# Eight bf16 products of zeros behind each of the first ten groups of the edge sums of a graph network and expert kernel

## The chip, the core and the metric

The kernel runs on one core of one Trainium2 chip, in one launch. The metric is the device time of that launch in microseconds (us): 1712.94 us, the median of three runs (1706.91 to 1715.12). Besides these there is one profiled execution, and every row of the trace comes from it.

## What is computed

Four layers follow one another over 2500 nodes with 256 features, each with a layer norm ahead of it and a residual behind it. The change lies in the first of them, the relational sums over 40000 edges that are sorted by destination.

```python
def _L0_gnn_ref(x, src, dst, etypes, basis, comp, loop_weight, bias_param):
    W = jnp.einsum('rb,bio->rio', comp, basis)
    H = jnp.einsum('ni,rio->nro', x, W)
    msg = H[src, etypes]
    agg = jax.ops.segment_sum(msg, dst, num_segments=N_NODES)
    return agg + x @ loop_weight + bias_param
...
x = x + _L0_gnn_ref(_layernorm(x, axis=-1), src, dst, edge_type_8, ...)
x = x + _L0_ffn_ref(_layernorm(x, axis=-1)[None], ...)[0]    # six experts, two taken, three layers each
x = x + _L1_gnn_ref(_layernorm(x, axis=-1), ...)             # attention over the edges, then a feed-forward
x = x + _L1_ffn_ref(_layernorm(x, axis=-1)[None], ...)[0]    # eight experts, two taken, plus the tokens
```

## The kernel before

**The stages.** `stage_tables` makes a table in DRAM with one row for each node and relation (`table_h`). `stage_sums_experts` then does two things in one stream: it sums the edges' messages (layer 1), and, as soon as a block of nodes has its sums, it runs that block through the experts of layer 2 and the projections that layer 3 wants. `stage_attention` is the second stream, with layers 3 and 4. A further path for graphs with very uneven nodes stands behind a branch and isn't taken here.

**The groups.** The 40000 edges lie in 314 tiles of 128, four tiles to a group, 79 groups. GpSimd gathers a tile's messages by an indirect DMA into a ring of 16 tiles (`hg`, L1147): before the first gather of a group it waits until the group four places earlier has been summed. VectorE makes the one-hot matrices of a group (`windows_of`, L1161). TensorE's `group(i)` multiplies each tile by its one-hot matrix of 42 columns (L1464); even tiles write rows 0 to 41 of the PSUM bank `psG`, odd ones rows 64 to 105, and a product with one column brings over what the last group left at its border (L1462, `follow`). ScalarE then copies the odd half out of PSUM (`odd`, L1398) and VectorE adds the two halves (`halves`, L1213). SyncE stores the sum in DRAM (L1643).

**Beside the first ten groups.** The destination nodes of the edges are also turned from columns to rows, for masks that the second stream reads. That is done in `pair(i)`, two portions for each of the groups 0 to 9: VectorE repeats the nodes (`repeat`, L1168), TensorE transposes them (`turn_nodes`, L1451), VectorE takes the result of the last pair out of PSUM (`take_nodes`, L1174) and makes the masks (L1181 to L1187). `turn_nodes` waits for both `repeat` and `take_nodes`.

**The order of the work.** It is fixed ahead by tables of places (`GROUP0`, `BLOCK0`), sorted into one list for each engine, so no engine reorders anything at run time. VectorE's list has `halves` of group i, then `prepare(i)`, which holds `windows_of(i + 2)`, `repeat` of pair i and `take_nodes` of pair i - 1. A node block has 256 nodes; there are ten. Block 0 needs the sums of the groups 0 to 8: SyncE stores group 8, waits for that store, loads the block's sums (`load_sums`, L1608), and VectorE's `norm(0)` (L1238) reads them. On TensorE, block 0 begins with a turn (L365), the router's layer (`hidden`, L1563) and the first expert layers (`layer`, L1486), with groups in between. `psH` has three banks, which `layer` uses in turn from then on; before that nothing uses it.

**The tile of zeros.** `g.none` (128 x 256, bf16) is zeroed once in `stage_tables` (L640). The second stream opens one PSUM group of each of its ten blocks with a product of its first row (L2389), of the same form as the products that the change adds.

Of the kernel before, what the change touches and what calls it, by code (L numbers as in the profile page):

```python
# [5 lines left out]
P = 128  # L6
# [6 lines left out]
D = 256  # L13
# [384 lines left out]
FIRST_LATER = 10  # L398
TABLES_FROM = NG // NB + 2
BESIDE_FROM = READY_AFTER[0]  # L400


def weights0(d, g):
# [615 lines left out]
def stage_sums_experts(nc, d, g, redo):  # L1019
# [3 lines left out]
    with ExitStack() as ctx:  # L1023
        p = "re0" if redo else "ex0"
# [40 lines left out]
        psH = m.ps("psH", [P, 3, 512])  # L1065
# [53 lines left out]
        def tiles(i):  # L1119
            return range(i * TP, min((i + 1) * TP, TE))  # L1120

        def pair(i):
            return (2 * i, 2 * i + 1) if 0 <= 2 * i < NSG else ()
# [4 lines left out]
        with nc.Block(no_gpsimd_drain=True) as block:  # L1128
# [27 lines left out]
            def _(dve):  # L1156
# [169 lines left out]
                def lowest(b):  # L1326
                    dve.wait_ge(s.mid_ready, b + 1)
                    nc.vector.tensor_tensor(q3[:, 0:B0[b], 2, :], rest[:, 0:B0[b], :], q3[:, 0:B0[b], 1, :], ALU.subtract).then_inc(s.q3_ready, 1)

                def program(_):  # L1330
                    if not redo:
                        for i in range(3):
# [48 lines left out]
            def _(act):  # L1381
# [6 lines left out]
                def root(sd, v, var_ready, std_ready, n, bt):  # L1388
                    act.wait_ge(var_ready, n + 1)
                    nc.scalar.activation(sd[:, 0:bt], v[:, 0:bt, 1], ACT.Sqrt, bias=g.eps[:, 0:1]).then_inc(std_ready, 1)  # L1390

                def program(_):
                    for what, b, e in orders["ACT"]:
                        if what == "odd":
# [50 lines left out]
            def _(pe):  # L1445
                def turn_nodes(n):
                    pe.wait_ge(s.rep_ready, n + 1)
                    pe.wait_ge(s.ab_ready, 1)
                    if n >= 2:
                        pe.wait_ge(s.dT_ready, n // 2 * 2)  # L1450
                    nc.tensor.transpose(psM[:, n % 2 * P:n % 2 * P + P], rep[:, n % 2, :, :].rearrange("p t a -> p (t a)"), g.ident[:, :]).then_inc(s.rep_turned, 1)  # L1451

                def group(i):
                    pe.wait_ge(s.oh_ready, i + 1)
                    if i >= 1:
                        pe.wait_ge(s.part_ready, i)
                    follows = 1 <= i < JOINED_FROM
                    second = i * TP + 1
                    for t in (i * TP, second, i * TP + 3, i * TP + 2) if follows else tiles(i):
                        at = t % 2 * (P // 2)  # L1460
                        if follows and t == i * TP + 2:
                            nc.tensor.matmul(psG[0:1, 0:D], g.follow[0:WG, i - 1:i], part[:, (i - 1) % SUMS, :], start=False, stop=False)  # L1462
                        pe.wait_ge(got[t % RING0], 16 * (t // RING0 + 1))
                        ins = nc.tensor.matmul(psG[at:at + WG, 0:D], oh[:, i % 3, t % TP, :], hg[:, t % RING0, :], start=(t <= second), stop=(t >= tiles(i)[-1] - 1))  # L1464
                    ins.then_inc(s.summed, 1)
                    for n in pair(i):
                        turn_nodes(n)

                def wait_for(what, b, e):

                    if before[what, b, e]:
                        pe.wait_ge(*taken(*before[what, b, e]))
# [66 lines left out]
                def program(_):  # L1539
# [10 lines left out]
                    for what, b, e in orders["PE"]:  # L1550
                        if what == "group":
                            group(b)
# [36 lines left out]
            def _(sp):  # L1589
# [21 lines left out]
                def load_beside(i):  # L1611
                    if i == BESIDE_FROM:
                        for j, w in enumerate((d.wq, d.wk, d.wv)):
                            sp.dma_start(g.wqkv[:, :, j * D:(j + 1) * D], w.rearrange("(k p) o -> p k o", p=P)).then_inc(s.later, 16)
                    if i == BESIDE_FROM + 1:
                        sp.dma_start(d.q3[3 * NP:3 * AGGR, :], g.none[0:WQ, :]).then_inc(s.later, 16)
                        for to, what in small(d, g):
                            sp.dma_start(to, what).then_inc(g.loaded1, 16)

                def program(_):  # L1620
                    if redo:
                        for b in range(NB0):
# [1494 lines left out]
```

## Time and profile before

| what | value |
|---|---|
| median of three runs | 1712.94 us (1706.91 to 1715.12) |
| the profiled execution's own time | 1714.21 us |
| its span, first to last instruction | 1712.7 us |
| TensorE busy | 1504.2 us, 88% of the span |
| VectorE, GpSimd, ScalarE busy | 60%, 45%, 36% |
| mean granted TensorE clock | 0.909 of full speed |

Busy time is what the profiler shows for an engine's own instructions; idle time of an engine that isn't the bottleneck costs nothing. The granted clock is the share of full speed (2.4 GHz) that the chip gave TensorE; a row with 0.50 is a stretch at 1.2 GHz. In a timeline row the columns are the start, the time up to the last end, the engine, the line, what it writes and reads, the shape (rows in * columns of weights, then output rows x elements), how many instructions, and in brackets how long the engine had been idle and what ended that. An f32 product is recorded as two instructions.

### The profile page before, as it was taken

Reading aid. Unit: us, or ns where it says so; the run is one execution under the profiler, and the core shown is the slowest. Engines: PE = TensorE matmul, PEld = TensorE weight load, DVE = VectorE, ACT = ScalarE, POOL = GpSimd, SP = SyncE. Lnnn points to the kernel's source line nnn. Section 1 sums busy time; section 2 is a strip of 40 time slices with the busy share of each in tenths; the row PEclk is TensorE's granted clock in tenths of the full one; section 3 lists DMA queues with packets and bytes.
Section 4 is the critical chain, followed back from the end, with each engine's and each line's share of the span. In section 5 each row is a group of like instructions: output and inputs, shape, how many; then the busy total and the mean of one; then the engine's idle time right before and its main releaser. Section 6 shows DMA issues by size and latency. Waiting matters only on the chain. (4 is left out here: it accounts for less than half of the span.)

```text
span 1712.7 us, 23723 instructions
## 1 busy us (share of the span) xinstructions
PE 1504.2 (88%) x6795; PEld 1013.7 (59%) x6795; DVE 1028.6 (60%) x2542; ACT 615.7 (36%) x1534; POOL 772.8 (45%) x738
## 2 busy tenths in 40 slices
PE   5999777999999999997347799898988989899995
PEld 2554313665566777776233467676766767677685
DVE  5533243335445555555388788787888779797332
ACT  3111001333233443443122345454545445455441
POOL 1100374656654777500487556473736456550000
PEclk9999755999999999999555699999999999999997
DMA  7447454456655566521598965565646565551000
GB/s 251 165 173 243 144 154 126 130 143 184 200 166 149 158 187 182 169 75 47 171 268 262 271 197 164 155 190 155 192 145 190 154 183 164 164 149 40 29 7 8
DMA packets 191572, 270.06 MB, mean 158 GB/s; under 512 B 28295, under 2 KB 156035, under 8 KB 188867
## 3 DMA queue, kind: packets, MB, share of 16 engines
q1 hardware_dynamic: 148419, 144.77, 26.9%
q0 software_dynamic: 43008, 123.61, 25.5%
q8 instruction: 60, 0.98, 0.2%
q14 instruction: 85, 0.70, 0.1%
HBM read 196.22 MB, written 72.06 MB: 157 GB/s over the span
## 5 line engine op out<-in xcount | busy, mean ns | idle before, releaser
L1884 POOL DMA_INDIRECT att_kv<-table_kv,g_srcI x314 | 364.0, 1159 | 239.3 <-issue 179.3
L1147 POOL DMA_INDIRECT ex_hg<-table_h,z_idx x314 | 312.7, 996 | 171.2 <-issue 85.6
L2408 PE MATMUL att_psR<-att_t,g_mw 128*128 128x256 f32 (+1 forms) x640 | 160.6, 397 | 0.0
L2435 PE MATMUL att_psR<-g_mw,att_h 128*128 128x256 f32 x640 | 158.3, 392 | 1.0 <-ACT att_h L2253 1.0
L749 PE MATMUL tab_psH<-e_u,tab_xT 128*128 128x512 f32 x320 | 143.6, 603 | 3.3 <-DVE e_u L530 3.3
L1876 POOL DMA_DIRECT2D table_o<-att_part x59 | 54.2, 918 | 201.2 <-DVE att_part L2003 120.1
L1464 PE MATMUL ex_psG<-ex_hg,ex_oh 128*42 128x256 f32 x628 | 134.8, 431 | 3.5 <-issue 1.9
L2408 PEld LDWEIGHTS att_psR<-att_t,g_mw 128*128 128x128 f32 x640 | 124.4, 204 | 17.2 <-issue 1.4
L2435 PEld LDWEIGHTS att_psR<-g_mw,att_h 128*128 128x128 f32 x640 | 121.7, 195 | 21.6 <-ACT att_h L2253 4.3
L1385 ACT ACTIVATE ex_h<-ex_psH,g_cols 128x256 f32<-128x256 f32 (+1 forms) x240 | 97.2, 464 | 95.5 <-PE ex_psH L1486 94.8
L1213 DVE TENSOR_TENSOR ex_part<-ex_psG,ex_odd 42x256 f32<-42x256 f32 x79 | 32.6, 413 | 146.7 <-ACT ex_odd L1398 146.4
L1486 PE MATMUL ex_psH<-ex_xT,e_experts 128*128 128x256 f32 (+1 forms) x480 | 115.6, 384 | 0.1
L2295 PE MATMUL att_psG<-att_kv,att_oh 128*42 128x264 f32 x628 | 108.8, 430 | 7.7 <-DVE att_kv L1991 7.4
L1904 DVE TENSOR_TENSOR att_kv<-att_kv,att_epb 128x1024 f32<-128x1024 f32 x79 | 96.0, 1215 | 30.1 <-DMA att_kv<-table_kv,g_srcI 22.9
L1499 PE MATMUL ex_psC<-e_experts,ex_h 128*128 128x256 f32 x480 | 114.0, 384 | 0.0
L2278 PE MATMUL att_psE<-g_we,att_eft 128*128 128x64 f32 x316 | 62.6, 331 | 57.9 <-DMA att_eft<-in_eft 57.4
L1486 PE MATMUL ex_psH<-ex_h,e_experts 128*128 128x256 f32 (+1 forms) x480 | 111.6, 377 | 0.0
L2278 PEld LDWEIGHTS att_psE<-g_we,att_eft 128*128 128x128 f32 x316 | 51.0, 230 | 95.4 <-DMA att_eft<-in_eft 74.0
L2099 DVE SCALAR_TENSOR_TENSOR att_acc<-att_psR,att_gate,att_acc 128x256 f32<-128x256 f32 x160 | 69.4, 474 | 59.5 <-PE att_psR L2435 59.5
L749 PEld LDWEIGHTS tab_psH<-e_u,tab_xT 128*128 128x128 f32 x320 | 61.4, 194 | 73.7 <-issue 72.5
L2253 ACT ACTIVATE att_h<-att_psR,g_cols 128x256 f32<-128x256 f32 (+1 forms) x160 | 66.2, 464 | 106.5 <-PE att_psR L2408 106.1
L1991 DVE TENSOR_TENSOR att_kv<-att_kv,att_p 128x1024 f32<-128x1024 f32 x79 | 95.5, 1209 | 9.1 <-ACT att_p L2206 8.9
(308 smaller groups left out, 2541.6 us busy)
## 6 DMA issues: line engine op xcount, KB each, us to landing
table_h<-tab_hs SPq DMA_DIRECT2D x20, 1024.0 KB, 4.0
att_eft<-in_eft SPq DMA_DIRECT2D x158, 64.0 KB
ex_db<-table_dst SPq DMA_DIRECT2D x79, 126.0 KB
table_ohT<-ex_ohT SPq DMA_DIRECT2D x79, 126.0 KB
att_ohT<-table_ohT SPq DMA_DIRECT2D x79, 126.0 KB
table_oh<-ex_oh SPq DMA_DIRECT2D x79, 84.0 KB
att_oh<-table_oh SPq DMA_DIRECT2D x79, 84.0 KB, 3.7
table_kv<-ex_qkv SPq DMA_DIRECT2D x10, 512.0 KB, 4.5
```

The source lines that it names most:

```text
L749: ins = nc.tensor.matmul(psH[:, c % 4, :], xT[:, b % 2, k, q * P:(q + 1) * P], Wr[:, k, j * 512:(j + 1) * 512], start=(k == 0), stop=(k == ...
L1147: nc.gpsimd.indirect_dma_start(hg[:, t % RING0, :], None, d.h[:, :], bass.IndirectOffsetOnAxis(ap=g.idx0[:, t:t + 1], axis=0)).then_inc(go ...
L1385: nc.scalar.activation((h1 if what == "A" else h2)[:, e % 2, o, 0:used(b)], psH[:, n % 3, o * BLK0:o * BLK0 + used(b)], ACT.Relu, bias=vec ...
L1464: ins = nc.tensor.matmul(psG[at:at + WG, 0:D], oh[:, i % 3, t % TP, :], hg[:, t % RING0, :], start=(t <= second), stop=(t >= tiles(i)[-1] ...
L1486: ins = nc.tensor.matmul(psH[:, n % 3, o * BLK0:o * BLK0 + w_], w[:, e, k, o * P:(o + 1) * P], x[:, k, 0:w_], start=(k == 0), stop=(k == D ...
L1499: ins = nc.tensor.matmul(psC[:, e % 2 * BT0 + q, :], h2[:, e % 2, k, q * P:(q + 1) * P], g.w3[:, e, k, :], start=(k == 0), stop=(k == DK - 1))
L1884: nc.gpsimd.indirect_dma_start(kv[:, t % (RINGC * TP), H:H + 2 * D], None, d.kv[:, :], bass.IndirectOffsetOnAxis(ap=g.srcI[:, t:t + 1], ax ...
L1904: nc.vector.tensor_tensor(k, k, epb[:, i % 2, :, :].unsqueeze(2).to_broadcast([P, TP, H, DH]), ALU.add).then_inc(s.added, 1)
L2278: ins = nc.tensor.matmul(psE[:, c * 2 * DH:(c + 1) * 2 * DH], eft[:, i % INS, c * P:(c + 1) * P], g.we[:, :], start=True, stop=True)
L2295: ins = nc.tensor.matmul(psG[at:at + WG, 0:H * VW], oh[:, i % 3, t % TP, :], kv[:, t % (RINGC * TP), 0:H * VW], start=(t <= second), stop= ...
L2408: ins = nc.tensor.matmul(out[:, c * CB:c * CB + used(b)], g.mw1[:, e, k, c * P:(c + 1) * P], t3[:, k, 0:used(b)], start=(k == 0), stop=(k ...
L2435: ins = nc.tensor.matmul(out[:, q * D:(q + 1) * D], h1[:, n % 3, k, q * P:(q + 1) * P], g.mw2[:, e, k, :], start=(k == 0), stop=(k == DK - 1))
```

## The change

Behind the edge products and the transposes of each of the groups 0 to 9, TensorE issues eight more products: one row of zeros (bf16) as 128 columns of weights, and the same row, spread to 512 elements, streamed through them. All eight write the third bank of `psH`; each starts anew, none waits for a semaphore or signals one, and nobody reads the bank before a layer of block 0 overwrites it.

```diff
@@ -398,6 +398,7 @@
 FIRST_LATER = 10
 TABLES_FROM = NG // NB + 2
 BESIDE_FROM = READY_AFTER[0]
+ZEROS_TO, ZEROS = 10, 8
@@ -1465,6 +1466,10 @@
                     ins.then_inc(s.summed, 1)
                     for n in pair(i):
                         turn_nodes(n)
+                    if i < ZEROS_TO:
+                        for _ in range(ZEROS):
+                            nc.tensor.matmul(psH[:, 2, :].rearrange("p (q c) -> p q c", c=D), g.none[0:1, 0:P],
+                                             g.none[0:1, :].unsqueeze(1).to_broadcast([1, 2, D]), start=True, stop=True)
```

In TensorE's list of the changed kernel the products of zeros stand between the transposes of a group and the edge products of the next one. These are the rows of the groups 0 and 1:

```order
74 L1465 MATMUL ex_psG<-ex_hg,ex_oh 42x256 x4
75 L1452 MATMUL ex_psC<-g_ident,ex_rep 128x128 x2
76 L1471 MATMUL ex_psH<-g_none 128x512 x8
77 L1465 MATMUL ex_psG<-ex_hg,ex_oh 42x256 x3
78 L1463 MATMUL ex_psG<-ex_part,g_follow 1x256
79 L1465 MATMUL ex_psG<-ex_hg,ex_oh 42x256
```

Nothing else moves, on TensorE or on another engine; the lines behind the first insertion have numbers higher by one, those behind the second higher by five.

## Rows read from the trace of the kernel before

**Rows 1.** Page, 40 slices of the span: TensorE's granted clock in tenths.
```profile
PEclk9999755999999999999555699999999999999997
```
**Rows 2.** Windows: stretch, its length, busy us of each engine, granted clock, DMA.
```profile
213.30:255.80 42.50, 30.77 (x83) 8.26 (x82) 17.57 (x89) 2.27 (x7) 32.35 (x34) 0.50 0.57 155
...
272.00:281.40 9.40, 9.33 (x26) 2.84 (x26) 4.01 (x20) 0.37 (x2) 5.86 (x6) 0.50 0.62 163
...
288.30:291.80 3.50, 3.50 (x9) 2.87 (x9) 0.42 (x1) 0.37 (x1) 2.54 (x3) 0.50 0.24 63
...
300.00:700.00 400.00, 394.55 (x1853) 265.02 (x1852) 195.06 (x642) 148.69 (x343) 257.39 (x259) 1.00 0.58 168
```
**Rows 3.** Timeline, all engines, from the end of group 1 to group 2.
```profile
209.76 1.08 PE L1464 MATMUL ex_psG<-ex_hg,ex_oh 128*42 128x256 f32 x2
...
210.88 0.37 ACT L1398 COPY ex_odd<-ex_psG 42x256 f32<-42x256 f32 x1 [6.70 <-PE ex_psG L1464]
...
211.28 0.42 DVE L1213 TENSOR_TENSOR ex_part<-ex_psG,ex_odd 42x256 f32<-42x256 f32 x1 [6.28 <-ACT ex_odd L1398]
...
212.13 0.47 DVE L1174 COPY ex_dT<-ex_psC 128x128 f32<-128x128 f32 x2
...
212.75 0.66 PE L1451 MATMUL ex_psC<-g_ident,ex_rep 128*128 128x128 f32 x2 [1.91 <-DVE ex_dT L1174]
...
213.34 1.94 PE L1464 MATMUL ex_psG<-ex_hg,ex_oh 128*42 128x256 f32 x6
```
**Rows 4.** Timeline, TensorE: the rest of group 2, and group 8.
```profile
216.14 1.08 PE L1464 MATMUL ex_psG<-ex_hg,ex_oh 128*42 128x256 f32 x2
219.14 0.66 PE L1451 MATMUL ex_psC<-g_ident,ex_rep 128*128 128x128 f32 x2 [1.92 <-DVE ex_dT L1174]
...
251.82 1.94 PE L1464 MATMUL ex_psG<-ex_hg,ex_oh 128*42 128x256 f32 x6
```
**Rows 5.** Timeline, TensorE: group 1, whose gathers were not all there.
```profile
205.54 1.08 PE L1464 MATMUL ex_psG<-ex_hg,ex_oh 128*42 128x256 f32 x2
206.78 2.11 PE L1464 MATMUL ex_psG<-ex_hg,ex_oh 128*42 128x256 f32 x4 [0.17 <-DMA ex_hg<-table_h,z_idx]
```
**Rows 6.** Timeline, all engines: between group 8 and block 0.
```profile
262.01 0.69 DVE L1238 TENSOR_TENSOR e_x<-e_x,e_u 128x512 f32<-128x512 f32 x1 [5.45 <-DMA e_u<-table_agg]
...
264.80 0.66 PE L1451 MATMUL ex_psC<-g_ident,ex_rep 128*128 128x128 f32 x2 [9.10 <-DVE ex_dT L1174]
...
269.55 0.94 POOL L1147 DMA_INDIRECT ex_hg<-table_h,z_idx  x1 [7.56 <-PE ex_psG L1464]
...
272.62 1.94 PE L1464 MATMUL ex_psG<-ex_hg,ex_oh 128*42 128x256 f32 x6
```
**Rows 7.** One line's instructions: the second stream's product of zeros, ns.
```profile
L2389 PE MATMUL att_psR<-g_none x10: 384/384/385, 982.0 to 1647.0; 1*128 1x512 bf16 x10
```
**Rows 8.** Timeline, TensorE at half clock: products in bf16 and in f32.
```profile
885.16 1.06 PE L2270 MATMUL att_psQ<-att_qw,att_ohT 126*128 126x256 bf16 x4
```
**Rows 9.** Timeline, all engines: the first expert layer, and what follows it.
```profile
288.31 3.74 PE L1486 MATMUL ex_psH<-ex_xT,e_experts 128*128 128x256 f32 x8
...
291.88 0.51 PE L1571 MATMUL ex_psW<-g_rw,ex_rhT 128*128 128x6 f32 x4
```
**Rows 10.** Timeline, TensorE: eight rows in, and what follows.
```profile
1674.08 1.85 PE L2427 MATMUL att_psR<-g_mb,att_gateT 8*128 8x256 f32 x4 [0.54 <-ACT att_gateT L2260]
1675.86 3.78 PE L2435 MATMUL att_psR<-g_mw,att_h 128*128 128x256 f32 x8
```
**Rows 11.** Windows of that place, columns as in rows 2.
```profile
1677.70:1681.10 3.40, 3.40 (x11) 3.01 (x10) 0.87 (x2) 0.00 (x0) 0.00 (x0) 0.50 0.00 0
1681.10:1690.00 8.90, 8.90 (x47) 8.23 (x46) 2.12 (x5) 2.22 (x6) 0.00 (x0) 1.00 0.00 0
```
**Rows 12.** Timeline, TensorE: a group at full clock, first and last products.
```profile
295.88 1.07 PE L1464 MATMUL ex_psG<-ex_hg,ex_oh 128*42 128x256 f32 x6
...
297.40 0.63 PE L1464 MATMUL ex_psG<-ex_hg,ex_oh 128*42 128x256 f32 x2
```

## The prediction, made before the changed kernel had run

> **What bounds the kernel now.** I read the page's slices first. TensorE is granted full speed through most of the span; the first digits under 9, 7, 5, 5, are the slices from about 171 to 300 us (each is a fortieth of 1712.7, 42.8 us), which hold the start of the first stream [rows 1]. The windows of that place show TensorE busy 30.77 of 42.50 us at 0.50 in the groups, busy 9.33 of 9.40 us and still at 0.50 behind the tenth group, and busy 394.55 of 400 us at 1.00 from 300 us on [rows 2]. So from 300 us the first stream is TensorE's, and whatever moves its start moves everything behind it.
>
> Next the timeline of one group. Its products take from 213.34 to 217.22 us (216.14 + 1.08), 3.88 us [rows 3, 4]. How a round closes is seen one group earlier: products end at 210.84, ScalarE copies the odd half at 210.88, VectorE adds the halves at 211.28, makes the next one-hot matrices and repeats the nodes, and takes the last pair out of PSUM from 212.13; the first of those two copies lets TensorE's transposes go at 212.75, after 1.91 us idle, and the next group starts at 213.34 [rows 3]. From transposes to transposes is 219.14 - 212.75 = 6.39 us; from group 2 to group 8 it is (251.82 - 213.34)/6 = 6.41 us [rows 3, 4]. In this loop each engine waits for the one before, and nothing outside it is late: gathers are waited for only in group 1, which lasts from 205.54 to 210.84, 5.30 us instead of 3.88 [rows 3, 5].
>
> Behind group 8 TensorE idles 9.10 us: the sum is stored, loaded back (VectorE waits 5.45 us for that load) and normed, and VectorE comes to the masks only then [rows 6]. GpSimd has by then filled its ring and waits 7.56 us for group 9 to be summed [rows 6]. From 272.0 us TensorE is busy throughout [rows 2].
>
> **The change part by part.** It removes nothing and adds 80 products of 512 columns, one row of bf16 zeros in, eight behind each pair of transposes.
>
> *The price of one.* The trace has the form only at full clock, where one takes 384 ns from start to end [rows 7]; how closely eight follow one another is not shown there. At half clock four bf16 products of 256 columns, 126 rows in, end within 1.06 us: 0.27 us each or less, so that 512 columns cost up to 0.53 us [rows 8]. Eight f32 products of 256 columns, with 128 columns of weights, pass from 288.31 to the next start at 291.88: 3.57 us for eight, 0.446 us each [rows 9], which is 535 clocks at 1.2 GHz. By these rows an f32 product of 256 columns costs about what twice as many bf16 columns do, so one of zeros should stand close to 0.446 us; 512 clocks alone, one for a column, would be 0.427 us. I take 3.5 us for eight, between 8 x 0.427 = 3.4 and 3.57. The outer bounds are half of it, 1.75 us, if the clock were full, and 5.2 us if each had to end before the next: 0.65 us each, as two products that start some 0.43 us apart end after 1.08 us [rows 3]. That a product has only one row in I take to save no time: the eight-row products of the second stream take 1.85 us for four of 256 f32 columns, 0.46 us each, like those with 128 rows [rows 9, 10].
>
> *What hides it.* Nothing in the loop. The products stand behind the transposes, which end TensorE's only wait, and ahead of the next group's products, which wait for nothing then. The queue is in order, so group i + 1 starts 3.5 us later, and with it ScalarE's copy, VectorE's halves and masks, and the next transposes. The 1.91 us that TensorE idles lie ahead of the transposes and can't take the zeros in. The one cover is in group 1: 3.5 us later its gathers are there, so its 5.30 us become 3.88 and 1.4 us come back.
>
> *The pause behind group 8.* The zeros of group 8 stand behind the transposes at 264.80, after the pause [rows 6], so they delay group 9 by their full length; those of group 9 delay group 10 (272.62) in the same way. GpSimd's ring waits for group 9 and is late by as much, with four groups gathered ahead. SyncE and VectorE get no new instruction.
>
> *The clock.* Whether the zeros lift it decides the sign. In this trace a busy TensorE has not been enough: it was busy 9.33 of 9.40 us with groups, transposes and the first turn, and the clock stayed at 0.50; it came up at the end of a stretch (288.3 to 291.8) that was nothing but products with 128 rows in and 128 columns of weights [rows 2]. The row nearest to one row of zeros is the products with eight rows in. They kept TensorE busy for 1.85 us from 1674.08, full products followed without a gap from 1675.86, and the clock was still 0.50 until 1681.10 [rows 10, 11]: more than 5 us of full products, where 3.6 us had done at 288.31. So products that use few rows have brought the clock no nearer, and one row is fewer than eight. I take the clock as 0.50 through all ten groups, as before, and the rise as coming in the first expert layer, later by the same shift. The Trainium skill ("TensorE: Matmul & The Clock Gate", Part 1) says that "the default state is throttled, and activity releases the throttle" and describes the monitor as watching how busy TensorE has been. Read as busy time, zeros would count in full, and the first rival below would be the forecast; the stretch at 272.0 speaks against that reading.
>
> *The sum.* Ten sets of 3.5 us are 35.0 us, less 1.4 us in group 1: +33.6 us. Behind that the first stream is TensorE's, with 5.45 us idle in 400 [rows 2], and the second starts when it ends, so all of it reaches the end. On the profiled execution's own 1714.21 us that is 1747.8 us; on the median, 1.3 us lower, **1746.5 us**, 2.0% slower.
>
> **The rivals.**
>
> *The clock comes up in the groups (faster).* Place: the zeros of the first few groups. A set then costs 1.75 us, 17.5 us for ten, less 1.4. A group at full clock lasts from 295.88 to 298.03, 2.15 us [rows 12], 1.73 less than now, 15.6 us over the groups 1 to 9; ten pairs of transposes of about 0.6 us save half, 3 us; and the 19 us between 272.62 and 291.88, nearly all busy, would save up to 9.5. That is 17.5 - 1.4 - 15.6 - 3 - 9.5 = -12.0 us: 1701 us. It decides in the change's favour once the clock is full for more than about three quarters of the ten groups and the start of block 0 (the two sums are +33.6 and -12.0). For it: the zeros make the longest unbroken stretches of TensorE's work there. Against it: the rows with eight rows in, and the idle 1.9 us of each round.
>
> *The clock flickers.* At full speed half of that time, the time lies in the middle between the two: +10.8 us, 1724 us. For it: in the second stream the clock changes within a few microseconds of mixed work. Against it: the same rows as above.
>
> *The products don't overlap.* At 5.2 us for eight, ten sets cost 52 us, +50.6 with group 1: 1764 us. Against it: the f32 products at half clock follow each other at 0.446 us [rows 9].
>
> *Later idle time takes some back.* TensorE's 5.45 us of idle time in 400 and the like in the second stream are all that there is to take: at most some 6 us, 1740 us. That the zeros aren't issued is excluded, since TensorE's list of the changed kernel holds them.
>
> **How the numbers follow.** Chances: the forecast 0.80, the full clock 0.06, the flicker 0.06, no overlap 0.03, some taken back 0.05. About 0.5%, 8.6 us, is what a measurement of this kernel can tell from no change: the three runs of before lie 8.2 us apart. The forecast's own range: sets of 3.4 to 3.65 us give +32.6 to +35.1 us, and the spread of the runs adds some 4 us on both sides: 1741 to 1752 us. To hold 8 in 10 I reach to 1738 us, which takes in the time taken back, and to 1754 us for longer seams; the full clock, most of the flicker and the products without overlap stay outside. Faster by over 0.5%: the full clock, 0.06. Within 0.5%: what of the flicker stays under 8.6 us and a weaker full clock, 0.04. Slower: 0.90.
>
> **What would show it.** Right: 80 products at L1471, some 0.43 us apart; clock 0.50 through the ten groups and on into block 0; transposes to transposes 9.9 us instead of 6.39, with the same 1.9 us idle; group 8 ending 26.6 us later (eight sets of 3.5 less 1.4) and group 10 starting 33.6 us later; the clock rising in block 0's first expert layer near 325 us; the second stream as long as before. Wrong: granted clock above 0.50 in the groups, or an idle wait that is shorter by the length of the zeros.

## The result, and the profile after

The changed kernel takes 1744.01 us (median of ten runs, 1740.61 to 1746.82); ten runs of the kernel before, the three of above among them, gave 1710.92 us (1703.95 to 1716.31). The ratio is 1.0197, with a 95% interval of 1.0177 to 1.0216: 33.1 us slower. The profiled execution took 1743.6 us, with a span of 1741.8; against the one shown of before (1714.21) that is 29.4 us.

The first fence is the line of the new products in the changed kernel (ns; minimum, median, maximum), the second TensorE's timeline of the first transposes, some of the ten rounds, the pause behind group 8 and the start of block 0. The third has two rows of TensorE's timeline of before, the first transposes and the turn of block 0.

```profile
L1471 PE MATMUL ex_psH<-g_none x80: 374/629/630, 204.2 to 302.6; 1*128 1x512 bf16 x80
```

```profile
203.54 0.69 PE L1452 MATMUL ex_psC<-g_ident,ex_rep 128*128 128x128 f32 x2 [1.15 <-DVE ex_rep L1169]
...
213.48 0.66 PE L1452 MATMUL ex_psC<-g_ident,ex_rep 128*128 128x128 f32 x2 [1.91 <-DVE ex_dT L1175]
214.07 3.59 PE L1471 MATMUL ex_psH<-g_none 1*128 1x512 bf16 x8
217.59 1.94 PE L1465 MATMUL ex_psG<-ex_hg,ex_oh 128*42 128x256 f32 x6
...
223.39 0.42 PE L1452 MATMUL ex_psC<-g_ident,ex_rep 128*128 128x128 f32 x2 [1.91 <-DVE ex_dT L1175]
223.75 2.62 PE L1471 MATMUL ex_psH<-g_none 1*128 1x512 bf16 x8
226.30 1.94 PE L1465 MATMUL ex_psG<-ex_hg,ex_oh 128*42 128x256 f32 x6
...
232.09 0.66 PE L1452 MATMUL ex_psC<-g_ident,ex_rep 128*128 128x128 f32 x2 [1.91 <-DVE ex_dT L1175]
232.69 3.59 PE L1471 MATMUL ex_psH<-g_none 1*128 1x512 bf16 x8
...
278.76 1.08 PE L1465 MATMUL ex_psG<-ex_hg,ex_oh 128*42 128x256 f32 x2
288.61 0.66 PE L1452 MATMUL ex_psC<-g_ident,ex_rep 128*128 128x128 f32 x2 [8.77 <-DVE ex_dT L1175]
289.20 3.59 PE L1471 MATMUL ex_psH<-g_none 1*128 1x512 bf16 x8
...
303.18 1.94 PE L1465 MATMUL ex_psG<-ex_hg,ex_oh 128*42 128x256 f32 x6
...
306.87 0.66 PE L365 MATMUL ex_psW<-g_ident,ex_xn 128*128 128x128 f32 x4
307.90 1.07 PE L1465 MATMUL ex_psG<-ex_hg,ex_oh 128*42 128x256 f32 x6 [0.37 <-issue]
```

```profile
204.92 0.69 PE L1451 MATMUL ex_psC<-g_ident,ex_rep 128*128 128x128 f32 x2 [1.15 <-DVE ex_rep L1168]
...
276.43 1.12 PE L365 MATMUL ex_psW<-g_ident,ex_xn 128*128 128x128 f32 x4
```

What to see: the idle time ahead of the transposes is the 1.91 us of before [rows 3, 4], and the set, the eight products of one group, stands behind it, whole. From its start to the next group's start a set is 217.59 - 214.07 = 3.52 us. From transposes to transposes is 223.39 - 213.48 = 9.91 us, where it was 6.39. One set, at 223.75, is short (2.55 us): there the clock was full for a moment. Behind the pause, which is 8.77 us instead of 9.10 [rows 6], the set of group 8 again stands on the path.

The sum of the profile: the ten sets take 34.2 us by their starts, group 1 takes 3.88 us instead of 5.30 [rows 5] and gives 1.4 back, the pause gives 0.3 back, and shorter transposes, waits and the last group some 0.6. That is 31.8 us. Counted from the first transposes (204.92 before, 203.54 now), the turn of block 0 is 31.8 us late (276.43 before, 306.87 now). From there the profiled pair differs: the clock came up at about 307 us, ahead of block 0's first expert layer, and not, as in the execution before, at about 292 us at that layer's end [rows 2, 9]. So this start of block 0 passed some 6 us faster, and 5 us were lost again later: 1.5 in the rest of the first stream, whose last expert product (`ex_psC<-e_experts`) starts at 805.9 us before and 831.7 now, and 3.3 behind it. The next section shows how far both vary from one execution to the next.

### The profile page after: what moved, and what is told of

It reads as the page before. It is cut to its first block and busy times, and to the rows that moved or that the text cites. A ratio compares the mean times of both kernels' runs of the same rounds, so it can differ in the third digit from the quotient of the medians.

```text
span 1741.8 us, 23883 instructions
## 1 busy us (share of the span) xinstructions
PE 1535.2 (88%) x6875; PEld 1022.9 (59%) x6875; DVE 1029.4 (59%) x2542; ACT 615.2 (35%) x1534; POOL 779.6 (45%) x738
## 5 line engine op out<-in xcount | busy, mean ns | idle before, releaser
L1889 POOL DMA_INDIRECT att_kv<-table_kv,g_srcI x314 | 368.8, 1174 | 239.3 <-issue 181.7
L1465 PE MATMUL ex_psG<-ex_hg,ex_oh 128*42 128x256 f32 x628 | 130.8, 424 | 3.7 <-issue 2.4
L1399 ACT COPY ex_odd<-ex_psG 42x256 f32<-42x256 f32 x79 | 29.1, 368 | 212.5 <-PE ex_psG L1465 212.1
```

The source lines that it names most:

```text
L1889: nc.gpsimd.indirect_dma_start(kv[:, t % (RINGC * TP), H:H + 2 * D], None, d.kv[:, :], bass.IndirectOffsetOnAxis(ap=g.srcI[:, t:t + 1], ax ...
```

## The experiments

Each experiment ran on one chip beside runs of the kernel before; each ratio is to those. "Mean clock" is the granted clock of the stretch from 205 to 300 us, which was 0.54 in both the kernel before and the changed one. Before, that stretch takes in 8 us of block 0 at full clock. From the first transposes to the turn of block 0, the ten groups alone, the clock was 0.50 before and 0.53 in the changed kernel.

**Both kernels in a second execution.** Both are as they were, one execution each.

> The kernel before, unchanged, for a second profile. Theory G (the short stretches at full clock in the ten groups of the changed kernel need no zeros: they come where the groups happen to lie well): a second execution may show one or two of them too, and the clock may rise at the start of block 0 earlier or later than 291.9 us. Rival H (the one-row zeros help to bring them about): again 0.50 without a break from about 192 us to the first expert layer.

> The changed kernel again, for a second profile. Theory A: transposes to transposes 9.9 us in most rounds, sets of 3.5 us, granted clock 0.50 in most of the ten groups; where the short stretches at full clock lie differs from the first profile.

The kernel before took 1702.28 us this time, the changed one 1744.00 us. The window from 205 to 300 us (columns as in rows 2), first of before, then of the changed kernel:

```profile
205.00:300.00 95.00, 67.98 (x227) 26.88 (x227) 37.02 (x178) 13.88 (x34) 62.63 (x65) 0.62 0.53 143
```

```profile
205.00:300.00 95.00, 70.33 (x176) 19.39 (x174) 25.95 (x126) 3.62 (x10) 45.15 (x46) 0.50 0.38 102
```

And the start of block 0 in each, TensorE's timeline, before and changed:

```profile
274.11 1.12 PE L365 MATMUL ex_psW<-g_ident,ex_xn 128*128 128x128 f32 x4
...
284.00 0.51 PE L1571 MATMUL ex_psW<-g_rw,ex_rhT 128*128 128x6 f32 x4
```

```profile
308.26 1.12 PE L365 MATMUL ex_psW<-g_ident,ex_xn 128*128 128x128 f32 x4
...
318.02 0.51 PE L1576 MATMUL ex_psW<-g_rw,ex_rhT 128*128 128x6 f32 x4
```

In the second execution of the changed kernel the clock was 0.50 without a break through all ten groups, so the short stretches at full clock aren't something that one-row zeros bring about each time. And in the second execution of before the clock also came up early in block 0: the turn to the first expert layer's end took 9.9 us (284.00 - 274.11), as 9.8 us in the changed one, against 15.5 us in the first profile of before (291.88 - 276.43). At that place the second pair is 34.0 us apart. The rest of the 41.7 us between these two executions lies in the second stream, which in the four profiles of the two kernels varies by some 10 us; runs of the kernel before alone reach from 1702 to 1721 us.

Neither execution of this pair has full clock in the ten groups, so it gives the cleanest sum. From the first transposes (202.30 us before, 203.32 changed) to the turn of block 0 are 71.8 and 104.9 us, 33.1 us more: ten sets of 3.52 us, less 1.5 in group 1 and 0.6 in the pause.

Theory G is borne out for the rise in block 0, but not for the short stretches: both profiles of before have none in the ten groups, while of the six profiles with products of one or 64 rows, above and below, five have one or two, and only the second of the changed kernel has none. Whether products with few rows help the clock up for a few microseconds stays open.

**Sixteen, and four, products instead of eight.**

```diff
-ZEROS_TO, ZEROS = 10, 8
+ZEROS_TO, ZEROS = 10, 16     # first run
+ZEROS_TO, ZEROS = 10, 4      # second run
```

> Sixteen one-row products of zeros behind each of the ten groups instead of eight. Theory A (a product of zeros costs its length on the path, and with one row in it brings the clock no nearer): a set is 2 x 3.53 = 7.06 us, ten sets 70.6, less 1.4 us in group 1: +69 us, about 1780 us, granted clock 0.50 through nearly all of the ten groups. Rival B (the clock follows how long TensorE is busy, and eight were only too few): TensorE is then busy in more than 0.85 of each round, the clock is full, sets cost 3.5 us and the groups 1.7 us less each: 35 - 1.4 - 15.6 - 3 - 9.5 = +6 us, about 1717 us.

> Four one-row products behind each group instead of eight. Theory A (each product costs its length on the path at half clock): a set is 4 x 0.44 = 1.77 us, ten sets 17.7 us, less some 1.2 us in group 1: +16.5 us over the kernel before, half of what eight cost. Rival E (a set has a fixed cost, such as a change of weights or of PSUM bank, beside the products): the cost would stay well above half of the change's 33 us, at 22 us or more.

Sixteen: 1773.54 us against 1709.53, ratio 1.0351 (1.0300 to 1.0402), +64.0 us by the medians; mean clock 0.52, with TensorE busy 81.53 of the 95 us. Four: 1728.50 against 1708.58, ratio 1.0120 (1.0087 to 1.0152), +19.9 us. So 4, 8 and 16 cost 20, 33 and 64 us, near to a line through nothing at 0.4 us a product; the four lie above it, but their interval (15 to 26 us) holds both the 16.5 us of theory A and the 22 us of the rival with a fixed cost. The profiles speak against a fixed cost in the set: by their starts, four products take 1.81 us (204.56 to 206.37) and sixteen 6.93 (205.24 to 212.17), 0.43 us for each further one and some 0.1 us beside. The rival with busy time (1717 us for sixteen) falls: TensorE was busy 13 us more of this stretch than before (81.53 against 68.28) and the clock stayed where it was.

**All 128 rows.** The place, the number and the columns are those of the change; the products use all rows of the tile of zeros.

```diff
-nc.tensor.matmul(psH[:, 2, :]..., g.none[0:1, 0:P],
-                 g.none[0:1, :].unsqueeze(1).to_broadcast([1, 2, D]), start=True, stop=True)
+nc.tensor.matmul(psH[:, 2, :]..., g.none[:, 0:P],
+                 g.none[:, :].unsqueeze(1).to_broadcast([P, 2, D]), start=True, stop=True)
```

> The same eight products at the same place, with all 128 rows of the tile of zeros in instead of one. Theory A (what counts is how many rows a product uses; one is too few): the clock comes up in the groups, sets cost 1.75 us, and the sum is -12 us if it stays full: 1699 us; it may fall again in the idle 1.9 us of a round and in the pause behind group 8, so anything from 1695 to 1725 us, but granted clock clearly above 0.50 between 205 and 300 us. Rival B (busy time): no difference to the change, about 1744 us, clock 0.50. Rival C (zeros switch nothing, so no number of rows of them helps): about 1744 us as well.

1719.85 us against 1709.53, ratio 1.0043 (1.0015 to 1.0070), +10.3 us by the medians. The window and one round of it, TensorE's timeline:

```profile
205.00:300.00 95.00, 68.08 (x282) 29.53 (x283) 36.34 (x177) 10.08 (x25) 63.15 (x64) 0.86 0.54 143
```

```profile
235.71 0.43 PE L1452 MATMUL ex_psC<-g_ident,ex_rep 128*128 128x128 f32 x2 [2.16 <-DVE ex_dT L1175]
235.98 1.89 PE L1471 MATMUL ex_psH<-g_none 128*128 128x512 bf16 x8
237.80 1.07 PE L1465 MATMUL ex_psG<-ex_hg,ex_oh 128*42 128x256 f32 x6
238.79 0.59 PE L1463 MATMUL ex_psG<-ex_part,g_follow 42*1 42x256 f32 x2
239.31 0.63 PE L1465 MATMUL ex_psG<-ex_hg,ex_oh 128*42 128x256 f32 x2
241.85 0.43 PE L1452 MATMUL ex_psC<-g_ident,ex_rep 128*128 128x128 f32 x2 [1.91 <-DVE ex_dT L1175]
```

With TensorE no busier than before (68.08 of 95 us, against 68.28 before and 70.00 in the changed kernel), the mean clock is 0.86, and 0.83 in the ten groups alone. A set costs 1.82 us and a round 6.14 us. Both rivals fall: zeros do bring the clock up, if they come in by 128 rows. But the time is a loss still, not the 12 us of gain that a full clock was reckoned at. At full clock a round with a set in it (6.14 us) is only 0.25 us shorter than one without it at half clock (6.39), and five of the ten sets met half clock, in whole or in part: by their starts the ten take 25.4 us instead of 17.5. So the turn of block 0 comes 4.5 us later than in the first profile of before, counted from the first transposes (281.39 - 205.37 = 76.02 us against 71.51).

The first stream as a whole doesn't show the 10 us, though. By the start of its last expert product (806.1 us, counted in the same way), it ends 0.3 us earlier than in the first profile of before and 2.9 us later than in the second. The profile loses its time behind that, where nothing was changed: from there to the end of the span it takes 913.4 us, the two of before 906.8 and 900.7. What lengthened this part is not shown.

**64 rows; and 128 rows with one column of weights.** The same edit with `g.none[0:64, ...]`, and with `g.none[:, 0:1]` as weights into one row of the bank.

> Eight products behind each group with 64 rows of zeros in. One row cost 33 us, 128 rows 10 us. If any good number of rows lifts the clock as 128 do: +10 us, granted clock at 1.00 in most of the groups from the second on. If the clock follows how many rows are used, 64 lie between: +15 to +30 us, with the clock at 1.00 in some rounds. If only all rows do: +33 us and 0.50.

> Eight products behind each group with 128 rows of zeros in and one column of weights instead of 128, so that each still streams 512 columns. Theory A1 (rows alone lift the clock): as with 128 columns, +10 us, clock at 1.00 in most of the groups. Rival A2 (rows and columns of weights both count, so that the groups' own products with 42 columns lift it little): one column is as good as nothing, +33 us and the clock at 0.50, as with one row.

64 rows: 1747.74 us against 1708.58, ratio 1.0220 (1.0190 to 1.0249), +39.2 us. 128 rows and one column: 1717.99 us, ratio 1.0059 (1.0040 to 1.0078), +9.4 us. The windows, in this order:

```profile
205.00:300.00 95.00, 70.00 (x180) 19.70 (x179) 27.63 (x134) 3.62 (x10) 46.84 (x47) 0.54 0.38 104
```

```profile
205.00:300.00 95.00, 67.69 (x272) 25.83 (x271) 35.67 (x174) 9.05 (x22) 61.23 (x62) 0.86 0.51 137
```

Half the rows did what one row did, 0.54 (0.53 in the ten groups alone, for both), and one column did what 128 columns did, 0.86 (0.83). The price of 64 rows has an interval of 32 to 43 us, which overlaps that of one row, 30 to 37. Theory A1 holds here; A2, by which columns count too, falls.

**One row, ahead of the transposes.** The loop with the products is moved ahead of the loop with `turn_nodes`; nothing else.

```diff
                     ins.then_inc(s.summed, 1)
+                    if i < ZEROS_TO: ...
                     for n in pair(i):
                         turn_nodes(n)
-                    if i < ZEROS_TO: ...
```

> The same eight one-row products, ahead of the transposes of their group instead of behind them. Theory A (behind the transposes nothing hides them; ahead of them TensorE idles 1.91 us in each round and 9 us behind group 8): the sets of the groups 1 to 7 cost 3.53 - 1.91 = 1.6 us each, that of group 0 3.53 - 1.15 = 2.4 us, that of group 8 nothing, that of group 9 3.53 - 2.75 = 0.8 us: 11.3 + 2.4 + 0.8 = 14.5, less up to 1.4 us in group 1: +13 us, about 1724 us, with the clock at 0.50. Rival D (the products cost by something else than their place in the queue, for example by what they do to PSUM or to the weights): as the change, about 1744 us.

1722.97 us against 1709.53, ratio 1.0078 (1.0052 to 1.0105), +13.4 us. TensorE's timeline of one round:

```profile
224.50 3.59 PE L1469 MATMUL ex_psH<-g_none 1*128 1x512 bf16 x8
228.02 0.69 PE L1452 MATMUL ex_psC<-g_ident,ex_rep 128*128 128x128 f32 x2
228.64 1.94 PE L1465 MATMUL ex_psG<-ex_hg,ex_oh 128*42 128x256 f32 x6
230.51 1.01 PE L1463 MATMUL ex_psG<-ex_part,g_follow 42*1 42x256 f32 x2
231.45 1.08 PE L1465 MATMUL ex_psG<-ex_hg,ex_oh 128*42 128x256 f32 x2
232.46 3.59 PE L1469 MATMUL ex_psH<-g_none 1*128 1x512 bf16 x8
```

The same 80 products cost 20 us less at this place, so it is their place in the queue that cost, and rival D falls. The wait ahead of the transposes is gone from these rows, and a round takes 232.46 - 224.50 = 7.96 us, 1.6 more than before, which is the 3.52 of the set less the 1.91 that were idle.

This run also has the plainest rows against busy time. Four windows in its groups show TensorE busy without a gap for 40 us, and the clock at 0.50:

```profile
225.00:235.00 10.00, 10.00 (x27) 2.84 (x26) 4.78 (x24) 0.37 (x1) 7.58 (x8) 0.50 0.56 146
235.00:245.00 10.00, 10.00 (x27) 2.85 (x27) 3.85 (x20) 0.37 (x1) 7.85 (x8) 0.50 0.51 144
245.00:255.00 10.00, 10.00 (x28) 2.68 (x24) 2.77 (x14) 0.37 (x1) 6.48 (x7) 0.50 0.55 144
255.00:265.00 10.00, 10.00 (x25) 2.69 (x25) 2.98 (x15) 0.74 (x2) 4.33 (x5) 0.50 0.35 91
```

**128 rows, ahead of the transposes.** Both edits together.

> Eight products with 128 rows of zeros in, ahead of the transposes. Theory A (rows count, and the place hides them): with the clock full a set of 1.75 us fits into the idle 1.91 us, a group takes 2.15 + 1.9 + 0.35 = 4.4 us, and the four gathers of a group (1.25 us apart) become the bound at 5.0 us: some 8 x 1.4 = 11 us less in the groups, perhaps some more at the start of block 0: 1690 to 1702 us, granted clock near 1.00 in the groups and 0.50 behind the pause. Rivals B and C (busy time; zeros don't switch): the clock stays at 0.50 and the time is that of the one-row products at this place, about 1724 us.

1700.50 us against 1709.53, ratio 0.9943 (0.9918 to 0.9969): 9 us less than before, at the slow end of the expected stretch. The mean clock is 0.94. In the groups the bound has moved to the gathers; this is TensorE's timeline of one round, with a wait for a gather in it:

```profile
219.33 1.90 PE L1469 MATMUL ex_psH<-g_none 128*128 128x512 bf16 x8
221.30 0.42 PE L1452 MATMUL ex_psC<-g_ident,ex_rep 128*128 128x128 f32 x2
221.66 0.63 PE L1465 MATMUL ex_psG<-ex_hg,ex_oh 128*42 128x256 f32 x4
223.46 0.63 PE L1465 MATMUL ex_psG<-ex_hg,ex_oh 128*42 128x256 f32 x2 [1.17 <-DMA ex_hg<-table_h,z_idx]
```

**The pause filled as well.** 36 products behind group 8, 12 behind group 9, and 12 at the start of the stream, all with 128 rows; in the second run those at the start are left out.

```diff
-                        for _ in range(ZEROS):
+                        for _ in range({8: 36, 9: 12}.get(i, ZEROS)):
```

> Products with 128 rows of zeros in, ahead of the transposes as in the run with eight at that place (9 us less than before), and where TensorE idles longest more of them: 36 behind group 8 (7.8 us at full clock, in a pause of 8.8), 12 behind group 9 (2.6 of 2.75) and 12 at the start of the stream (2.6 of 7). Theory A (the idle time hides them, and the clock then stays full through the pause): group 9 and what follows run at full clock, 1.7 us less for group 9, 0.9 for its set, and the first set is 1.8 us shorter: another 3 to 5 us off, 13 us less than before, about 1697 us. Rival F (the start of block 0 is bound by the load and the norm behind group 8, or the groups by the gathers, so that a full clock there saves nothing more): the same 9 us less, about 1700 us.

> As the run with the pause filled, but without the 12 products at the start of the stream, which there took 5.17 us at half clock and held up TensorE's first real product by about 2 us. Theory: with the groups bound by the gathers after the first few, the start is worth at most those 2 us: the same time as with them or up to 2 us less, 1694 to 1696 us, 0.7 to 0.8% under the kernel before. Rival: the first sets run at half clock again without them, 2 to 3 us more, 1698 us.

With the start: 1695.86 us against 1708.58, ratio 0.9930 (0.9909 to 0.9952), 12.7 us less by the medians. Without it: 1697.39 us against 1707.43, ratio 0.9947 (0.9928 to 0.9965). The pause in the first of the two, TensorE's timeline:

```profile
244.85 7.94 PE L1469 MATMUL ex_psH<-g_none 128*128 128x512 bf16 x36
253.58 0.44 PE L1452 MATMUL ex_psC<-g_ident,ex_rep 128*128 128x128 f32 x2 [0.78 <-DVE ex_dT L1175]
253.95 1.07 PE L1465 MATMUL ex_psG<-ex_hg,ex_oh 128*42 128x256 f32 x6
```

Group 9 begins at full clock here, as theory A has it; at 12.7 us both theories' numbers lie inside the interval (8 to 15 us). Filling the pause doesn't always bring that about: in the profile of the run without the start, the same 36 products left 1.97 us idle behind them, the clock was 0.50 again from 258 to 264 us, and group 9 ran at half clock.

What the products at the start are worth stays open, since the two intervals overlap. The forecast for leaving them out, 0.7 to 0.8% under the kernel before, lies at the edge of the interval (0.35 to 0.72%), and the rival's 1698 us is nearer to the time. The forecast also took from the rows that they hold up TensorE's first real product by about 2 us; with them it starts 11.3 us behind the last product of the stage ahead (197.58 against 186.28), without them 7.4 us, so it is some 4 us. Both kernels beat the kernel before and the change, and these products, too, are read by nobody.

## Why the prediction came out

**The price.** Eight products were put at 3.5 us and measured 3.52 us; the f32 rows at half clock were the right neighbours. The rival without overlap (5.2 us) is excluded by that row. That a single row in saves no time is seen too: a set with 128 rows took the same at half clock (205.85 to 209.40, 3.55 us, in the run with 128 rows). The Trainium skill ("TensorE: Matmul & The Clock Gate", "Why this matters for your kernels") says as much for a single product with few rows, and these two numbers agree.

**What hides it.** The step said that the idle 1.91 us can't take the zeros in, because they lie ahead of the transposes and the zeros behind. The move ahead of the transposes tested that by itself: 13.4 us instead of 33.1, with 13 expected from the same rows. Group 1 gave back the 1.4 us, and the set behind the pause cost its full length, as put. Up to the turn of block 0 these terms hold in the second pair to within half a microsecond, 33.1 us of the 33.6. One reading was off: from 272 us on TensorE wasn't busy throughout before, but idled 1.16 us ahead of the router's layer at 282.52 us. The changed kernel idles the same 1.16 us at that place, so nothing was hidden in it.

**The clock.** The step took it as 0.50 through all ten groups. That missed in a part: in the first profile two short stretches were at full clock (near 223 and 298 us). The first shortened a set by a microsecond, and the second profile had none. The rise was put at the first expert layer, near 325 us; in both profiles it came 15 to 18 us sooner, at 307 and 310 us, while the groups around block 0's turn ran. This is worth about 6 us. Of the two profiles of before, one has the late rise, and the prediction was made from it, and the other the early one; so how much of the 6 us cancels can't be told.

The reason that was given, that a product with few rows brings the clock no nearer, was then only inferred from rows with eight rows in, and these are weak ground: the clock was full until about 1674.3 us (0.64 in the window from 1674 to 1675 us) and fell while they ran, so they show a fall and not a rise that failed to come. What the runs show at this place is that zeros with one or 64 rows in leave the clock at 0.50 for most of the groups, and zeros with 128 rows don't. Whether the few rows do nothing at all is the open question of the short stretches. The Trainium skill ("TensorE: Matmul & The Clock Gate", Part 1), read as busy time, gave the rival at 1701 us. Here busy time didn't tell: 81.53 of 95 us with one row in went with 0.52, 68.08 with 128 rows with 0.86, and 40 us without a gap with 0.50.

**The sum and the rivals.** +33.6 us were forecast and +33.1 measured, with an interval of 30 to 37; by the first profiled pair alone it would have been 29.4, by the second 41.7, because in the first pair only the changed kernel had the early rise in block 0, and because the second stream varies by more than the price of a set from one execution to the next. The prediction had it "as long as before"; from the last expert product to the end of the span it took 906.8 and 900.7 us in the two profiles of before, 910.1 and 908.5 in those of the changed kernel, and 905.1 to 918.0 in all eleven with products of zeros. Two profiles of before are too few to say that the zeros lengthen it, and why they should is not known. So the terms in the groups are shown, but that the sum came within half a microsecond is luck: the early rise and the second stream, several microseconds each, lie outside it.

The rival with the full clock was wrong in its reckoning as well as in its condition. With 128 rows in, where the clock came up, the ten sets took 25.4 us instead of the 17.5 reckoned, and of the 9.5 us at the start of block 0 nearly 6 are had in one of the two profiles of before, without zeros. It gave a gain only together with another place.

## What to carry to other kernels

Work that is there only to keep TensorE's clock up belongs ahead of a wait, where the engine idles, and not behind it: in this kernel the same eight products cost 33 us behind the wait, 13 ahead of it, and with all rows in gained 9. Before such products are priced, look in the trace for what the engine had been doing where the clock rose and where it stayed down although the engine was busy. And where the clock changes by itself between executions, take the price of an edit from many runs and the place of it from the profile, not both from one pair.

## What the runs showed of the hardware that was not expected

Eight products of zeros with 64 rows in left the mean clock at 0.54, as one row did, and with 128 rows it was 0.86, whether the weights had 128 columns or one. Operands that are all zero were no hindrance. TensorE was busy for 40 us without a gap, with products of one row between those of the groups, and the clock stayed at 0.50. And executions of the same kernel differ by up to 18.5 us (1702.33 to 1720.85 in 24 runs of before), with the clock rising at about 292 us in one profile and 276 in another.
